# The last block of an adjacency matrix: its first two quarter loads made one half load

**Profile.** The page is one execution under the profiler, slowest core; times in us unless marked ns, Lnnn a source line. Parts: engine busy times, 40 slices in busy tenths (PEclk is TensorE's granted clock), DMA queues, the critical chain, the costliest instruction groups (busy, mean ns, idle before and its releaser), DMA issues.

```text
span 238.7 us, 4618 instructions
## 1 busy us (share of the span) xinstructions
PE 203.6 (85%) x1568; PEld 174.8 (73%) x1568; DVE 167.7 (70%) x636; ACT 45.6 (19%) x102; POOL 163.0 (68%) x303
## 2 busy tenths in 40 slices
PE   0786884999999999999976788888999999999960
PEld 0564762888888888888865666666877999999960
DVE  0599998248778778576446566489557599888892
ACT  2044652000001010000100100010119433344320
POOL 7999999999977878764999511113103977766661
PEclk9999998899999999999999999999999999999996
DMA  7999999999999999999999999999895011111112
GB/s 150 230 159 107 104 105 107 105 105 107 105 107 105 105 106 106 106 106 106 105 105 106 106 105 104 106 101 98 59 303 161 0 38 46 44 32 46 44 53 59
DMA packets 28779, 24.17 MB, mean 101 GB/s; under 512 B 5059, under 2 KB 27604, under 8 KB 28756
## 3 DMA queue, kind: packets, MB, share of 16 engines
q0 software_dynamic: 21312, 16.79, 77.0%
q1 hardware_dynamic: 6896, 6.69, 9.2%
q10 hardware_dynamic: 548, 0.41, 0.7%
HBM read 72.10 MB, written 2.10 MB: 311 GB/s over the span
## 4 chain that ended last, share of the span: by engine, by line
PE 34%; DMA 32%; DVE 17%; POOL 9%; issue 3%; ACT 1%; DVEq 1%; POOLq 0%
DMA adj_home<-in_adj_dram 32%; PE bank L828 15%; PE bank L909 10%; POOL adj_home L356 4%; DVE y_parts L533 4%; POOL adj_home L352 3%; DVE turned_home L504 3%; DVE x_res L535 3%; PE bank L879 2%; PE bank L882 2%; PE bank L880 2%; DVE bn L472 2%; DVE adj_home L735 1%; POOL rstd L408 1%; DVE mv L475 1%
## 5 line engine op out<-in xcount | busy, mean ns | idle before, releaser
L828 PE MATMUL bank<-y_parts,turned_home 128*128 128x257 f16 x1024 | 121.2, 276 | 13.9 <-DVE turned_home L504 10.4
L828 PEld LDWEIGHTS bank<-y_parts,turned_home 128*128 128x128 fp8e4 x1024 | 100.2, 99 | 31.6 <-issue 11.8
L356 POOL DMA_DIRECT2D adj_home<-in_adj_dram x116 | 64.0, 558 | 0.9 <-POOLq L944 0.9
L504 DVE STREAM_TRANSPOSE turned_home<-adj_home 128x256 uint32<-128x256 uint32 x127 | 48.4, 418 | 22.7 <-DMA adj_home<-in_adj_dram 22.5
L406 POOL TENSOR_TENSOR var<-mv,eps_const 128x1 f32<-128x1 f32 x31 | 5.9, 191 | 42.1 <-DVE mv L563 42.1
L909 PEld LDWEIGHTS bank<-adj_home,turned_home 128*128 128x128 f32 x256 | 30.4, 192 | 0.9
L909 PE MATMUL bank<-adj_home,turned_home 128*128 128x128 f32 x256 | 30.7, 275 | 0.0
L292 ACT ACTIVATE xn_hi<-bank 128x512 fp32r<-128x512 f32 x7 | 4.2, 598 | 127.4 <-PE bank L808 127.4
L322 ACT ACTIVATE turned_home<-bank,b_sel 128x512 f32<-128x512 f32 x28 | 18.4, 693 | 19.6 <-PE bank L882 19.5
L788 PE MATMUL bank<-wg,xs 128*128 128x256 f32 x64 | 17.5, 420 | 5.2 <-DVE x_res L535 4.0
L408 POOL TENSOR_TENSOR rstd<-var,neg_half 128x1 f32<-128x1 f32 x31 | 17.3, 557 | 2.4
(11 more groups left out here) (129 smaller groups left out, 233.5 us busy)
## 6 DMA issues: line engine op xcount, KB each, us to landing
adj_home<-in_adj_dram POOLq DMA_DIRECT2D x116, 128.0 KB, 25.2
out_dram<-adj_home SPq DMA_DIRECT2D x32, 64.0 KB
x_res<-in_x_dram SPq DMA_DIRECT2D x14, 128.0 KB, 6.6
adj_home<-in_adj_dram POOLq DMA_DIRECT2D x16, 64.0 KB, 42.2
adj_home<-in_L_ffn_W_dram SPq DMA_DIRECT2D x1, 1024.0 KB, 5.4
adj_home<-in_adj_dram POOLq DMA_DIRECT2D x16, 32.0 KB, 40.2
adj_home<-in_L_ffn_b_dram SPq DMA_DIRECT2D x1, 512.0 KB, 8.8
x_res<-in_x_dram ACTq DMA_DIRECT2D x2, 128.0 KB, 3.3
```

Source lines behind the costliest of these rows:

```text
L356: pool.dma_start(adj_8[s][L * q:L * q + L, :, :], adj_v[i // E8, i % E8, q]).then_inc(adj_in[s], 16)
L504: dve.transpose(adj_t[i % TURNS][:, c // P:(c + QP) // P, :, :].rearrange("p w r e -> p w (r e)").bitcast(U32) .rearrange("p w (m c) -> p ...
L828: mm = pe.matmul(p_agg[i % 4], adj_t[i % TURNS][:, t // E4, :, t % E4], y_parts[:, t, :], start=(t == 0), stop=(t == T - 1))
```

**Timings so far.**

- median of 3 runs: 241.11 us (240.71 to 242.44)
- the profiled execution: 240.55 us, span 238.7 us
- TensorE busy: 203.6 us (85%)
- VectorE busy: 167.7 us (70%)
- GpSimd busy: 163.0 us (68%)
- ScalarE busy: 45.6 us (19%)
- adj loads (software queue): 21312 packets, 16.79 MB
- loads in halves, 64 KB each: 16
- loads in quarters, 32 KB each: 16

**Task.**

```python
# graph part
n = layernorm(x)
a = adj.astype(float32)
deg = a.sum(axis=1, keepdims=True)
x = x + concat([a @ n / deg, n], axis=1) @ weight + bias
# expert part: one batch of 4096 tokens, 8 experts, top 2, the same choice for all tokens
z = layernorm(x)
logits = mean(z, over tokens) @ Wr + br        # softmax, capacity scale, softmax, top 2
h = gelu(z @ W1[e] + b1[e]);  y = h @ W2[e] + b2[e]
x = x + layernorm(sum over chosen e of w[e] * y + z) * gamma + beta
```

**Modification.** The first two quarters of LAST are loaded as one piece of 2 KB runs, four DMA issues in place of eight. Both land on one semaphore, `half_in[2]`; the turns of quarter 0 and quarter 1 both wait for it. Quarters 2 and 3 are loaded and waited for as before.

```diff
-        half_in = [sem(f"half_in{k}") for k in range(2)]
-        last_in = [sem(f"last_in{k}") for k in range(Q)]
+        half_in = [sem(f"half_in{k}") for k in range(3)]
+        last_in = [sem(f"last_in{k}") for k in range(2)]
...
-            sp.wait_ge(last_in[Q - 1], 16 * Q)
+            sp.wait_ge(last_in[1], 16 * Q)
...
                 if i >= HALVED:
-                    landings = last_in if i == LAST else (adj_in[s], half_in[i - HALVED])
-                    cols = QS // len(landings)
-                    for k, landed in enumerate(landings):
+                    half = QS // 2
+                    pieces = (((0, half, half_in[2]), (half, half + QP, last_in[0]), (half + QP, QS, last_in[1])) if i == LAST
+                              else ((0, half, adj_in[s]), (half, QS, half_in[i - HALVED])))
+                    for c0, c1, landed in pieces:
                         for q in (0, 2, 1, 3):
-                            pool.dma_start(adj_8[s][L * q:L * q + L, :, k * cols:k * cols + cols],
-                                           adj_v[i // E8, i % E8, q][:, :, k * cols:k * cols + cols]).then_inc(landed, 16)
+                            pool.dma_start(adj_8[s][L * q:L * q + L, :, c0:c1],
+                                           adj_v[i // E8, i % E8, q][:, :, c0:c1]).then_inc(landed, 16)
...
             def turn_last(k):
-                dve.wait_ge(last_in[k], 16 * Q)
+                dve.wait_ge(half_in[2] if k < 2 else last_in[k - 2], 16 * Q)
```

**Outcome.** Change in run time: +0.34%.

| | before | changed |
|---|---|---|
| median | 241.41 us | 242.17 us |
| ratio | | 1.0034 (95%: 1.0020 to 1.0047) |
| the profiled execution, its span | 240.55 us, 238.7 us | 242.22 us, 240.4 us |

The change costs 0.8 us (0.0034 x 241.41), clear of the noise and far under 1%. The two profiled executions lie 1.7 us apart, twice that: the one of before ran 0.9 us under its median, the changed one at its median.

The account below looks back on a forecast made before the run. The adj stream feeds the kernel, but a slackless chain through the last aggregate sets its end. The 0.2 us stream gain was off the path; a later addition shifts the chain about 0.6 us: 241.11 to 241.6 us, between 240.8 and 242.5 us.

Parts of the forecast that it names:

- a shift of about 0.6 us: TensorE and VectorE after the second quarter's turn: everything behind it, through routing to the experts' part, comes 0.6 us later.
- The path that it named: At the kernel's end: a slackless chain through the last aggregate on TensorE and VectorE, then routing and the experts' part.
- 0.2 us of stream time: In the adj stream: two quarters merged into one half take 2.60 us instead of 2.79 us.
- this gain lies off the path: In the adj stream: the 0.2 us gain does not count, since TensorE was queued from the second quarter on.
- the half at 168.9 instead of 169.1: Last block's load: the half lands near 168.9, 0.2 us before the second quarter's estimated landing at about 169.1.
- an earlier landing of quarters 2 and 3 gives nothing: Last block's end: the last two quarters land 0.2 us earlier without gain, since TensorE is behind them.
- the late addition of the block before: VectorE, between the two turns: the 0.93 us addition starts 0.6 us late, moving the second turn from 169.68 to 170.3.
- the later start of the addition: VectorE: the addition begins only when the half's first turn (0.45 us) ends at 169.4, 0.6 us later than 168.75.
- way to the other side: Half's load: cheaper 2 KB requests land it by 168.3; the chain keeps its place or gains 0.2 us: 240.9 us.

Follow-up runs that it names:

- a later series: The changed kernel run again with no edit, for another trace, against the kernel before: 242.25 us against 241.07 us, ratio 1.0056 (1.0034 to 1.0079).

**Why the prediction was right, and where it was off.**

The prediction was 241.6 us with a shift of about 0.6 us, counted from the 241.11 us of the first three runs; measured were 242.17 us against 241.41 us, a shift of 0.8 us, within its range and on its side of no change. The path that it named is the one that lost time. That the sizes agree so well is partly luck: one term was too large, and one delay of over 1 us in some executions it didn't have at all.

**The main cause is the common wait.** VectorE may no longer turn the first quarter of the last block when it lands, but only when two quarters have, and TensorE, which had eight products of it to do meanwhile, has nothing. In the kernel before, these products began at 168.77, while the second quarter was landing; in the changed kernel TensorE idled 1.67 us and began them at 170.68 (0.50 us in the traces in which no completion count was late, of which more below). With the quarter loads left as they were and only the two waits made one, the kernel took 242.42 us against 241.23 us, ratio 1.0048 (1.0026 to 1.0069): the wait alone gives a loss that needs nothing else. In its one trace it added 0.67 us from the turn of the block before to the start of the last products, close to the 0.6 us forecast; the medians say more, 1.2 us, with an interval of 0.6 to 1.7 us. Whether the rest is noise or something else, no trace shows.

**The longer runs of memory in the half give back a quarter of a microsecond, which is not enough.** Forecast was 0.2 us of stream time. Counted from the block before, the two quarters had landed 2.82 to 2.86 us behind it as quarters (three traces) and 2.60 to 2.61 us behind it as a half (three of five traces; the other two have the late count told below): about 0.25 us. The forecast said that this gain lies off the path. That was not right in its words: the landing of the half now opens the path, so the gain counts, and the prediction's own sum had taken it in (the half at 168.9 instead of 169.1). That an earlier landing of quarters 2 and 3 gives nothing did hold: in all traces with the half TensorE went from the products of the first two quarters through those of quarters 2 and 3 without waiting for a transfer.

**VectorE's order was given too much.** The prediction made the late addition of the block before (0.93 us between the two turns) the carrier of the whole shift. With both turns moved ahead of that addition the kernel took 241.84 us, ratio 1.0021 (1.0002 to 1.0041), which the interval of the changed kernel overlaps, and in its trace the distance to the last products fell by 0.25 us only. The step that failed is that only the second turn was costed: behind the common wait TensorE has 1.07 us of the first quarter's products to do, which nearly cover the time between the ends of the two turns (they lie 1.24 us apart, and begin 1.26 us apart). The order could be mended and the loss of overlap would stay.

**Summed up**, an execution with nothing else in the way loses about 0.42 us (0.67 less 0.25; measured +0.42 and +0.43 in two traces), less than the 0.6 us forecast. The term that was too large is the later start of the addition, put at 0.6 us: counted from the turn of the block before, it started 2.98 us behind instead of 2.51, 0.47 us later. For it starts 0.37 us after the first turn's start and not behind the turn's 0.45 us, and the half landed 2.60 us behind the block before, where 168.9 meant 2.68 us.

**What the prediction did not have is the late completion.** In two of three traces of the changed kernel one of 64 completion counts of the half came 1.14 and 1.19 us behind the 63rd, and the start of the last products moved by 1.59 and 1.66 us instead of 0.43 us. The measured 0.8 us (and 1.35 us in a later series, ratio 1.0056, 1.0034 to 1.0079) lies between the two cases. In both late traces a 16 KB transfer of TensorE's instructions had ended about 1.2 us before that count (168.86 to 170.07, 168.52 to 169.70). The Trainium skill, "Runtime: NRT & Kernel Launch", section "Instruction fetch mechanics", says that each engine's instructions are refilled by DMA in blocks of 16 KiB; the 16,384-byte transfers in the traces agree.

That the transfer delays the half is seen in the packets of both traces: the half's packets stop for 0.34 and 0.42 us, and the first of the last two begins 17 and 16 ns before the transfer's end. In the three traces of kernels with the half and without a late count they don't stop. The records don't say which DMA engine moved a packet; that these last packets shared the transfer's engine is inferred from these times. It is also open why the count then came 1.14 and 1.12 us behind the start of the last packet, where it came 0.36 to 0.42 us behind it in the others. No run isolates the cause: with 64 further instructions on TensorE the transfer ran 4 us earlier and the one trace had no late count, but the time, 1.0024 (1.0008 to 1.0040), can't be told from the changed kernel's 1.0034 (1.0020 to 1.0047). And the place in time alone doesn't decide. In the kernel before the transfer ran from 168.03 to 168.92 as well, and all counts of the second quarter were there at 169.06; if it held a count there, it was one of the third quarter, which was complete only at 170.54. How often the late count occurs stays open.

The prediction's way to the other side, a half that lands by 168.3 so that the chain keeps its place, did not come: the earliest had its last count at 169.37, and none landed less than 2.6 us behind the block before.

**What to carry to other kernels.**

At the end of a stream that feeds a chain, the size of the last pieces is set by the work that the consumer can do between landings, not by the rate: here two quarters made one half landed about 0.25 us sooner and cost 0.67 us of overlap. Before merging two waits, look at what the engine two steps on was doing while the second piece landed. And compare traces by distances from a common event, such as the turn of the block before: the profiled spans lay 1.7 us apart where the medians lay 0.8 us apart.

**What the runs showed of the hardware.**

- Runs of 1, 2 and 4 KB (256, 512 and 1,024 B written as fp8) had packets of 60, 98 and 173 ns; over stretches of 2 us or more the stream moved 105 to 106 GB/s in whole blocks, 100 to 101 GB/s in halves (107 in one stretch) and, in the quarters of block 31 where all four were loaded as such, 93 to 99 GB/s. Halving the run so cost about 4% of the rate from 4 to 2 KB, and 2 to 8% from 2 to 1 KB.
- The completion counts of a piece don't come together, and how far apart they lie differs from one execution to the next. Block 30's second half had its 60th count at 165.94 and its last at 166.22 us in the trace of before, and at 165.83 and 167.50 us in the trace with the common wait. Block 30's last count came between 165.87 and 167.63 us, a scatter of 1.8 us over eight traces.
- A 16 KB instruction transfer takes 0.89 to 0.98 us on the queue of instructions beside a saturated stream and comes every 18 to 21 us while TensorE does these products; 64 more instructions moved it earlier by 4 to 5 us (from 167.97 to 164.08 us, and in the kernel before from 168.03 to 162.79). Where a piece has little slack, its place in time may matter: in two traces the last packets of a piece began only as it ended.
- A DMA's completion count came 0.36 to 0.42 us behind the start of the piece's last packet in three traces with the half, and 1.12 to 1.14 us behind it in the two in which the transfer stood in front.
